# Two-layer cross-attention on eight cores: how the second layer's probabilities are turned, and how its work is ordered and banked

**Profile.** One profiled execution on the slowest core, in us unless ns is written; L12 is line 12 of the kernel. 1 busy time (PEld: TensorE's weight loads), 2 busy tenths in 40 slices (PEclk: granted clock), 3 DMA queues, 4 the chain that ended last, 5 costly groups with the idle time before them and its releaser, 6 DMA issues.

```text
span 99.4 us, 1643 instructions; the slowest of 8 cores (96.3 to 99.4 us)
## 1 busy us (share of the span) xinstructions
PE 86.2 (87%) x526; PEld 67.7 (68%) x526; DVE 59.8 (60%) x143; ACT 66.2 (67%) x213; POOL 48.1 (48%) x62
## 2 busy tenths in 40 slices
PE   5972999498769999999989999999999999999800
PEld 5952959195547977878965589855999649795800
DVE  1000013698956869659794978766777718358581
ACT  5020004899796998989899989967999788371100
POOL 5999000066950145968613994684055582503030
PEclk9999589999999999999999999999999999999998
DMA  1989899995100000000000000000000000000113
GB/s 26 225 133 337 162 242 364 385 309 187 53 0 0 3 3 0 0 0 7 0 0 0 0 0 0 0 7 3 0 3 0 0 0 0 7 0 0 49 56 106
DMA packets 5064, 6.63 MB, mean 67 GB/s; under 512 B 320, under 2 KB 3264, under 8 KB 5056
## 3 DMA queue, kind: packets, MB, share of 16 engines
q1 hardware_dynamic: 5056, 6.53, 22.9%
HBM read 6.00 MB, written 0.52 MB: 66 GB/s over the span
## 4 chain that ended last, share of the span: by engine, by line
PE 61%; DMA 13%; ACT 10%; issue 5%; DVE 4%; SPq 3%; POOLq 1%; DVEq 0%; POOL 0%
PE scores L789 14%; DMA wq_raw<-wq_dram 13%; PE acc L789 12%; PE job L789 9%; PE turned_main L936 8%; PE job L966 6%; PE job L996 2%; PE job L947 2%; PE job L949 2%; ACT pt_tail L406 2%; DVE keys_lo L637 2%; PE turned_main L789 2%; ACT keys_hi L406 2%; ACT v_tail_hi L406 1%; ACT exps L503 1%
## 5 line engine op out<-in xcount | busy, mean ns | idle before, releaser
L354 POOL TENSOR_TENSOR probs<-exps,inv_sums 128x512 f32<-128x512 f32 (+1 forms) x32 | 21.7, 702 | 20.9 <-DVE inv_sums L670 20.8
L503 ACT ACTIVATE exps<-scores,neg_max 128x154 f32<-128x154 f32 x64 | 24.2, 390 | 2.9 <-DVE neg_max L664 1.7
L664 DVE TENSOR_REDUCE neg_max<-scores 128x2 f32<-128x308 f32 x32 | 15.1, 476 | 6.8 <-PE scores L789 6.2
L360 POOL TENSOR_TENSOR cT_lo<-pt_main,cT_hi 128x512 fp32r<-128x512 f32 x4 | 5.1, 1277 | 16.6 <-ACT cT_hi L406 16.6
L503 ACT ACTIVATION_READ_ACCUMULATOR exps<-scores,neg_max 128x1 f32 x64 | 13.0, 204 | 0.0
L789 PE MATMUL scores<-keys_hi,qT_hi 128*128 128x308 f32 x32 | 11.6, 363 | 0.8 <-ACT exps L503 0.6
L789 PEld LDWEIGHTS scores<-keys_hi,qT_hi 128*128 128x128 f32 x32 | 6.1, 190 | 6.1 <-issue 3.4
L936 PE MATMUL turned_main<-ident,probs 128*128 128x128 f32 x64 | 9.8, 276 | 0.2 <-ACT pt_main L406 0.2
L789 PE MATMUL scores<-keys_lo,qT_hi 128*128 128x308 f32 x32 | 9.7, 304 | 0.0
L789 PE MATMUL scores<-keys_hi,qT_lo 128*128 128x308 f32 x32 | 9.7, 303 | 0.0
L936 PEld LDWEIGHTS turned_main<-ident,probs 128*128 128x128 f32 x64 | 7.4, 140 | 2.8 <-issue 2.0
(11 more groups left out here) (136 smaller groups left out, 214.2 us busy)
## 6 DMA issues: line engine op xcount, KB each, us to landing
pt_main<-wk_dram SPq DMA_DIRECT2D x2, 512.0 KB, 11.0
wq_raw<-wq_dram SPq DMA_DIRECT2D x2, 512.0 KB, 13.4
pt_main<-wv_dram SPq DMA_DIRECT2D x2, 512.0 KB, 12.4
wo_raw<-wo_dram SPq DMA_DIRECT2D x2, 512.0 KB, 13.5
x_cols<-xT_dram SPq DMA_DIRECT2D x1, 512.0 KB, 7.9
out_dram<-yT SPq DMA_DIRECT2D x4, 128.0 KB, 1.8
wk_s<-wk_dram SPq DMA_DIRECT2D x1, 256.0 KB, 3.2
wq_s<-wq0T_dram SPq DMA_DIRECT2D x1, 256.0 KB, 6.9
```

Source lines behind the costliest of these rows:

```text
L354: last = pool.tensor_tensor(dst, exps[:, s % RING, :, first:first + width], inv_sums[:, t, :].unsqueeze(2).broadcast_to([P, HG, width]), A ...
L360: return pool.tensor_tensor(dst, whole, hi.bitcast(F32), ALU.subtract)
L503: last = act.activation(exps[:, s % RING, h, :], bank_of("scores", s, pair)[:, a * J:(a + 1) * J], ACT.Exp, bias=neg_max[:, t, h:h + 1], a ...
L664: dve.tensor_reduce(neg_max[:, t, 2 * pair:2 * pair + 2], two, AX.X, ALU.max, negate=True)\
```

**Starting point.**

- time, median of 3 runs: 102.06 us (101.37 to 102.07)
- span of the profiled execution, slowest core: 99.4 us (the 8 cores: 96.3 to 99.4)
- PE (TensorE matmul) busy: 86.2 us, 87%
- ACT (ScalarE) busy: 66.2 us, 67%
- DVE (VectorE) busy: 59.8 us, 60%
- POOL (GpSimd) busy: 48.1 us, 48%
- DMA: 5064 packets, 6.63 MB
- chain that ended last: PE 61%, DMA 13%, ACT 10%, issue 5%, DVE 4%

**Task.**

```python
def reference(x, ctx, Wq0, Wk0, Wv0, W_Q, W_K, W_V, W_O, gamma, beta):     # x (4,1024,256), ctx (4,154,256)
    # layer 0: one head of 256
    q, k, v = x @ Wq0, ctx @ Wk0, ctx @ Wv0
    x = softmax(q @ k.T * 256 ** -0.5) @ v + x
    # layer 1: 16 heads of 64, W_Q, W_K, W_V (256,1024), W_O (1024,256)
    Qh, Kh, Vh = heads(x @ W_Q), heads(ctx @ W_K), heads(ctx @ W_V)
    scores = Qh @ Kh.T / 8 + triu(-1e9, k=1)          # (4,16,1024,154)
    out = merge(softmax(scores) @ Vh) @ W_O
    y = x + out
    return (y - mean(y)) * rsqrt(var(y) + 1e-5) * gamma + beta
```

**Change tried.** For groups 0 to 2 the probabilities are no longer turned by TensorE. VectorE transposes the 32x32 blocks of a step's 640 columns from SBUF to SBUF (`shuffle`), and when a group has its four tiles, 16 DMAs on SyncE's queue move the blocks between partitions, SBUF to SBUF (`move`). Group 3 is still transposed by TensorE and copied out. The attending of a group is one unit of eight plain fp32 matmuls for four heads (tails of 32 rows and 64 columns each, mains of 128 rows and 64 columns), in place of two pairs with fp32r tails and zero-padded value tails. The last group is attended as three tiles and one. The sums lie in three banks (two tiles, one tile, one tile), and moments, centring, scaling and store go tile by tile. The values' product is plain fp32 and no longer fp32r in three parts, so the splitting of `wv` and of the context falls away. All inputs but gamma and beta lie in one packed array, each piece contiguous by partition and loaded by one DMA each. The order lists of all engines are new, the eight banks are assigned by a list of their own, and matmuls of a product wait for each operand singly.

```diff
+SHUFFLED = 3
+RANGES = (((0, NT),), ((0, NT),), ((0, NT),), ((0, 3), (3, NT)))
+SUMS = ((0, 1), (2,), (3,))
+PACKED = (("first", KD * D + KD * JZ), ("wq0", KD * D), ("x0", KD * N // 2), ("x1", KD * N // 2), ("wv0", KD * D),
+          ("wk0h", KD * HALF), ("wq0h", KD * HALF), ("wk1h", KD * HALF), ("wv0h", KD * HALF), ("wv1h", KD * HALF),
+          ("mask", J), ("wq1h", KD * HALF), ("wo0h", PAIRS // 2 * D), ("wo1h", PAIRS // 2 * D))
 ORDERS = {
     "tensor": """
...
+        warm, keys0 0, keys0 1, mix 0, mix 1, scores0 0, scores0 2, scores0 3, scores0 1, values0_main,
+        values0_tail, turn0 0, turn0 1, turn0 2, turn0 3, keys 1, keys 0, y 0, y 1, keys 2, keys 3, queries 1,
+        queries 0, scores 0 1, queries 2, scores 0 0, scores 1 0, scores 1 1, scores 2 0, scores 3 0,
...
+        scores 11 0, scores 12 1, scores 12 0, scores 13 1, scores 13 0, attend 0 0, keep 0, scores 14 1,
+        keep 1, scores 14 0, scores 15 0, project 0 1, project 0 0, project 0 2, scores 15 1, project 1 0,
+        turn 12, project 1 1, project 1 2, attend 1 0, turn 13, turn 14, turn 15, project 2 2, project 2 1,
+        project 3 0, project 2 0, project 3 2, project 3 1, attend 3 1, attend 3 0, attend 2 0, keep 2,
...
     "scalar": """
...
+        keys0_out 1, mix_out 0, mix_out 1, exp0 0, exp0 3, exp0 2, exp0 1, values0_main_hi, values0_tail_hi,
+        turn0_main_hi, turn0_tail_hi, turn0_tail_again, keys_hi 1, keys_hi 0, y_hi 0, y_hi 1, keys_hi 2,
+        keys_hi 3, queries_hi 1, queries_hi 0, wq_hi 2, queries_hi 2, exp 0 1, exp 0 0, exp 1 1, exp 1 0,
...
     "vector": """
...
+        inverse 4, max 7 0, max 6 1, max 7 1, inverse 5, masked 8 0, masked 8 1, inverse 6, max 8 1, max 9 1,
+        max 8 0, inverse 7, shuffle 4, shuffle 5, shuffle 6, inverse 8, shuffle 7, queries_lo 7, max 10 1,
...
+            def move(g):
+                for t in range(NT):
+                    sp.wait_ge(*done("shuffle", g * NT + t))
+                for item in readers_before(g):
+                    sp.wait_ge(*done(*item))
+                for a in range(BLOCKS):
+                    for b in range(BLOCKS):
+                        sp.dma_start(pt[b * TR:(b + 1) * TR, g % 2, a], blocks[a * TR:(a + 1) * TR, g % 2, b])\
+                          .then_inc(moved[g], 16)
...
+            def shuffle(s):
+                g, t = divmod(s, NT)
+                dve.wait_ge(*done("norm", s))
...
+                dve.transpose(blocks[:, g % 2, :, t].rearrange("p b h n -> p h b n"),
+                              probs[:, s % RING, :].rearrange("p (h b n) -> p h b n", h=HG + 1, b=BLOCKS))\
+                   .then_inc(made["shuffle"], 1)
...
             def values(h):
-                pe.wait_ge(ctx_lo, 1)
-                pe.wait_ge(wv_lo, 2 * (h + 1))
+                pe.wait_ge(loaded[f"wv{h}h"], 16)
                 free_bank("values", h)
-                product(bank_of("values", h)[:, :], [tuple(c[:, k, :] for c in ctx_s) for k in range(KD)],
-                        [tuple(w[:, k, h * HALF:(h + 1) * HALF] for w in wv_parts) for k in range(KD)])\
-                    .then_inc(values_ready, 1)
+                whole(bank_of("values", h)[:, :], lambda k: ctx[:, k, 0:JM], lambda k: wv_s[:, h, k, :])\
+                    .then_inc(made["values"], 1)
...
+            def attend(g, r):
+                tiles = range_tiles(g, r)
+                n = (tiles.stop - tiles.start) * P
+                if g < SHUFFLED:
+                    pe.wait_ge(moved[g], 16 * BLOCKS * BLOCKS)
...
+                def turned(part, h):
+                    return pt[part, g % 2, :, tiles, h, :].rearrange("p b t n -> p t b n")
+
+                for h in range(HG):
+                    part, a = slice(h * TR, (h + 1) * TR), h % 2
+                    pe.matmul(rows[h // 2][pair_rows(a), 0:n], v_tail[part, g, :], turned(part, HG),
+                              start=True, stop=False, skip_group_check=True)
...
+                for h in range(HG):
+                    cols = slice((HG * g + h) * DK, (HG * g + h + 1) * DK)
+                    last = pe.matmul(rows[h // 2][pair_rows(h % 2), 0:n], v_main[:, cols], turned(slice(0, P), h),
+                                     start=False, stop=True, skip_group_check=True)
+                last.then_inc(made["attend"], 1)
```

More of the change, by code:

```diff
@@ L46 @@
 ORDERS = {
     "tensor": """
[L48 to L52, removed]
@@ new lines @@
+    "gpsimd": """
+        wq_lo 0, y_lo 0, y_lo 1, wq_hi 1, wq_lo 1, wq_lo 2, norm 0, norm 1, norm 2, norm 3, wq_lo 3, wo_lo 0,
+        norm 4, norm 5, norm 6, norm 7, norm 8, norm 9, norm 10, norm 11, norm 12, norm 13, norm 14, norm 15,
+        rstd 0, rstd 1, rstd 2, rstd 3""",
+    "sync": """
+        move 0, move 1, move 2, store 0, store 1, store 2, store 3""",
+}
+BANK_USERS = (
+    """keys0 0, values0_main, queries 1, scores 1 1, scores 3 1, scores 5 1, values 1, scores 10 1, attend 0 0 1,
+    attend 1 0 0, tail 3 1, attend 2 0 0""",
+    """scores0 2, turn0_main, y 0, queries 2, scores 5 0, scores 8 0, queries 6, scores 13 1, scores 14 0,
+    attend 1 0 1, attend 3 0 1""",
+    """values0_tail, keys 2, scores 1 0, scores 6 0, scores 7 0, queries 7, scores 12 0, acc 0""",
+    """scores0 3, y 1, scores 0 0, scores 4 0, values_tail, scores 8 1, scores 11 1, scores 14 1, tail 3 0,
+    attend 3 0 0""",
+    """mix 0, scores0 1, keys 3, scores 0 1, queries 3, values 0, scores 10 0, attend 0 0 0, turn 12, turn 15,
+    attend 3 1 0""",
+    """warm, mix 1, keys 0, queries 0, scores 2 0, scores 4 1, scores 6 1, scores 9 0, scores 13 0, scores 15 1,
+    turn 13, attend 2 0 1""",
+    """keys 1, scores 2 1, queries 4, scores 7 1, scores 11 0, scores 15 0, turn 14, attend 3 1 1, acc 2""",
+    """keys0 1, scores0 0, turn0_tail, scores 3 0, queries 5, scores 9 1, scores 12 1, acc 1""",
+)
@@ new lines, in listed, with places @@
+def listed(items):
+    return [(item.split()[0], *map(int, item.split()[1:])) for item in items.split(",")]
+ORDERS = {engine: listed(items) for engine, items in ORDERS.items()}
+BANK_USERS = [listed(users) for users in BANK_USERS]
+BANK_OF = {user: n for n, users in enumerate(BANK_USERS) for user in users}
+def places():
+    place = {}
+    for engine, items in ORDERS.items():
+        counts = {}
+        for item in items:
+            counts[item[0]] = counts.get(item[0], 0) + 1
+            place[item] = (engine, counts[item[0]])
+    return place
@@ L132, in bank_before, with range_of, sums_place, takers @@
     return users[at - 1] if at else None
-def cross_attention(nc, xT, ctxT, causal, wq0T, wk0, wv0, wq, wk, wv, wo, gamma, beta, out):
+def range_of(g, t):
+    return next(r for r, tiles in enumerate(RANGES[g]) if t in range(*tiles))
+def sums_place(t):
+    return next((n, tiles.index(t)) for n, tiles in enumerate(SUMS) if t in tiles)
+def takers(user):
+    kind, at = user[0], user[1:]
+    return {
+        "warm": lambda: (), "fill": lambda n: (),
+        "keys0": lambda m: (("keys0_out", m),), "mix": lambda m: (("mix_out", m),),
+        "values0_main": lambda: (("values0_main_lo",),), "values0_tail": lambda: (("values0_tail_lo",),),
+        "scores0": lambda t: (("exp0", t),),
+        "turn0_main": lambda: (("turn0_main_lo",),),
+        "turn0_tail": lambda: (("turn0_tail_lo",),),
+        "y": lambda m: (("y_add", m),),
+        "keys": lambda g: (("keys_lo", g),), "values": lambda h: (("values_out", h),),
+        "values_tail": lambda: (("values_tail_out",),), "queries": lambda p: (("queries_lo", p),),
+        "scores": lambda s, pair: (("exp", s, pair),),
+        "turn": lambda s: (("turned_out", s),), "tail": lambda g, r: (("tail_out", g, r),),
+        "attend": lambda g, r, pair: (("attend_lo", g, r, pair),),
+        "acc": lambda n: tuple(("centre", t) for t in SUMS[n]),
+    }[kind](*at)
+def readers_before(g):
+    if g == 0:
+        return tuple(("keys", other) for other in range(G))
+    if g == 1:
+        return ("values", 0), ("values", 1), ("values_tail",)
+    return (("attend", g - 2, len(RANGES[g - 2]) - 1),)
+def cross_attention(nc, packed, gamma, beta, out):
     es = ExitStack()
@@ L176, in cross_attention @@
         v_main = sb("v_main", [P, H * DK])
[L178 to L179 removed]
+        v_tail = sb("v_tail", [P, G, DK])
         qT = split("qT", [P, 4, N])
@@ L292, in cross_attention, with done, pair_rows, range_cols @@
+        def done(*item):
+            engine, count = place_of(*item)
+            return sems[engine, item[0]], count
+        def pair_rows(a):
+            return slice(a * DK, (a + 1) * DK)
+        def range_cols(g, r):
+            return slice(RANGES[g][r][0] * P, RANGES[g][r][1] * P)
+        def range_tiles(g, r):
+            return slice(*RANGES[g][r])
         out_v = out.rearrange("(t p) d -> t p d", p=P)
@@ L319, in _ @@
-            for n in range(2):
-                rows = slice(n * PAIRS // 2, (n + 1) * PAIRS // 2)
```

(139 more changed lines are left out.)

937 lines of the change are left out of this document (404 added, 533 removed), and 3 rows, old and new, of the table FIRST_BANKS.

**Estimate beforehand.** TensorE was taken to bound the second layer. Start 22 us, stretch 61 and end 4.5 summed to 87.5 us of span; with 2.7 us between span and time, about 90.5 us, range 86.5 to 96.

**After the run.** Change in run time: -13.6%.

| | before | after |
|---|---|---|
| median time | 102.06 us (101.37 to 102.12) | 88.50 us (87.63 to 90.68) |
| ratio, 95% interval | 1 | 0.864 (0.857 to 0.870) |
| profiled execution, span of the slowest core | 99.4 us | 87.0 us (this execution took 88.75) |
| first layer's values begin on TensorE, median of the 8 cores | 8.8 us | 10.4 us |
| first layer's mix begins on TensorE, median | 10.4 us | 6.2 us |

The rows from the first layer's values on are read from each core's timeline; the mix is the first layer's keys multiplied by its query weights, from which its scores are made.

What follows compares the result with a forecast made beforehand.

Steps and rivals of the forecast that it cites:

- The 2.7 us: Between span and measured time: 2.7 us, added to the predicted span of 87.5 us to give about 90.5 us.
- its terms for the stretch: TensorE, first queries to last matmul, 65.4 us: minus 6.6 for turns, minus about 2 waits, plus 3 to 4 fp32; about 61.
- The start: Before the first queries: wq's rounding off ScalarE's path and contiguous packets bring them at 21 to 23 us, not 28.7.
- TensorE's turns: Second layer's stretch: twelve turns leave TensorE, counted at 0.55 us a step, 6.6 us in all.
- Waits in the stretch: Around 32 to 35 us and between steps: some 5 us of waits; freer banks and shorter ScalarE list return about 2.
- Plain fp32 for values and tails: Values and attending's tails on TensorE: plain fp32 costs more TensorE time, an estimated 3 to 4 us.
- The step that failed outright: Moves of groups 0 and 1 between partitions: claimed to end long before they are read; no size given.
- The end: After TensorE's last matmul: one tile in place of two saves about 0.7 us, leaving 4.5 us.
- The rival: VectorE's shuffle three times as long, or holding up GpSimd: 20 us more on VectorE, about 104 us; chance of slower 0.05.

**Why the prediction came out right, and where its terms did not.**

The forecast was 90.5 us, 86.5 to 96, almost surely faster; measured were 88.5 us in place of 102.06, a ratio of 0.864 (0.857 to 0.870). The direction and its two parts were right, an earlier start of the second layer and less work for TensorE in it. That the sum came so close is in part luck: on the slowest core it expected 22 us of start, 61 of stretch (TensorE from the first queries to its last matmul), 4.5 of end and 2.7 between span and time, and measured were 19.2, 62.6, 5.2 and 1.75, so misses of -2.8, +1.6, +0.7 and -0.95 us largely cancelled. The 2.7 us set a median time against another execution's span; within one execution the two lie 1.7 to 1.9 us apart. Two of its sums were also rounded up: its terms for the stretch give 59.8 to 60.8 us and not 61, and its four terms 90.2.

**The main cause.** Of the 13.5 us that the median core's span lost, 8.0 came from the start: TensorE begins the queries at 19.2 us and no longer at 27.2. Some 5.4 us of it are won up to the first layer's product with its values, which begins at 15.3 us in place of 20.7: TensorE no longer does the first layer's values, for whose weights it waited until 8.8 us, ahead of the mix (the first layer's keys multiplied by its query weights, from which its scores are made), and ScalarE no longer rounds wq ahead of its first exponentials. With the rounding put back there alone, the queries began at 22.4 us and the kernel was 3.5% slower. With only the loads put back in rows they began 1.0 us later. With both put back and the values ahead of the mix they began at 26.9 us, and the kernel took 94.9 us (ratio 0.936); these values' place alone wasn't run. That the last figure is so near the old 27.2 is chance: this kernel loads the first layer's value weights later than the old one did, so its first layer was 2.2 us later than the old one, while the time behind it stayed 2.5 us shorter. So the orders of work are shown to carry the start of the new kernel; how the old one's 5.4 us divide among them is not.

The other 2.5 us of the start lie between the first layer's product and the queries, 4.0 us in place of 6.5. No run separated them. Part of them only moved: the product for the values' tails, 1.07 us of TensorE, stood ahead of the queries and now stands in the stretch.

The remaining 5.5 us of the 13.5 came from the stretch, 65.4 to 59.9 us. With the turns put back on TensorE it was 63.8 us (ratio 0.902).

**The start.** The prediction called it the larger term, by the load of wq at which ScalarE stood, and put the queries at 21 to 23 us. They came at 19.2, so the term is mis-sized by some 3 us. It had read the wait off the slowest core, where ScalarE's first exponential began 2.1 us after the first maximum was there; on the median core of the old kernel it was 0.4 us. And it did not count the mix, which stood behind the first layer's values and their load. With that order back in the new kernel, TensorE waited until 12.5 us on the slowest core and then ran at half clock, which the granted clock of 0.50 from 10 to 15 us shows; it was 0.66 in the kernel before and 1.00 in the new one. By "TensorE: Matmul & The Clock Gate" of the Trainium skill (Part 1: The HAM clock gate), the idle array falls to 1.2 GHz; the trace agrees, with 0.50 behind the waits.

**Order alone is not enough.** A similar reordering in the old kernel, with the values and the rounding of wq behind the first layer's scores and exponentials, made it 1.9% slower (0.6 to 3.1%). It brought the first exponential 3 us forward, but the scores ran at half clock and the values now stood ahead of the turns, so the first layer's product came at 21.0 us and no earlier than before (20.7). Behind it the queries took 7.9 us and no longer 6.5, with the rounding of wq now among ScalarE's work there. So this reordering doesn't bring the gain by itself. Which of the new kernel's other changes let it (no splitting of wv and of the context, the low parts of y on GpSimd, other places for the keys and the values' tails) was not separated, and no other reordering of the old kernel was tried.

**TensorE's turns.** Counted as 6.6 us by 0.55 us a step. Between a kernel with both turns and moves and one whose moves don't hold anything the stretch differed by 5.7 us. This term was right to a microsecond.

**Waits in the stretch.** The prediction took some 5 us of the 65.4 for waits and expected 2 of them back. TensorE's idle time in the old stretch was 1.0 us in all, on every core: pieces of the chain that lie on ScalarE are not idle time of TensorE. With the turns put back in the new kernel the idle time was 0.2 us and the stretch 1.6 us shorter than the old one; 0.8 us of that is idle time, and the other 0.8 us isn't separated.

**Plain fp32 for values and tails.** Said to cost 3 to 4 us, an estimate for which no row stood, it cost nothing. Half of the values took 1.31 and 1.42 us against 1.51 and 1.39 in three parts, and the attending of a group 2.89 us against 2.94 (twice 0.23 + 0.23 + 1.01).

**The step that failed outright** was that the moves of groups 0 and 1 end long before they are read. It had looked at bytes and landing, and not at the issuing. SyncE issues the 48 DMAs at 0.62 us each (median), and with a few slower ones a group took it 10.9 to 11.1 us on the slowest core. The moves of group 0 landed at 46.95 us there, 1.4 us before TensorE read them. Those of group 1 were issued from 45.7 to 56.8 us, the last landed at 60.0, and TensorE stood for 3.4 us and then took 4.34 us for 2.89 us of work at the lower clock. Some 1.6 us of this wait is the last landing, 3.74 us where 2.1 is the median; no run explains it. On the other cores TensorE stood 0 to 1.4 us for group 1, and 0.6 to 1.2 us for group 2. With four issues in place of sixteen, for the same bytes, none of these waits was left; all eight cores had a stretch of 58.1 us, 1.8 us less than the median of 59.9, and the kernel was 2.5% faster (2.2 us). "DMA: Bandwidth & Descriptors" of the Trainium skill (Rules for kernel authors) says that spreading DMAs over several issuing engines only saves the sequencer's issue time. Here that time is just what held the chain; no run tried a second queue.

**The end.** One tile in place of two was to save 0.7 us, and the end stayed at 5.3 to 5.4 us. On the slowest core TensorE's last matmul ends at 81.8 us, but VectorE first finishes the results of the tiles ahead in its list and begins the statistics of the last tile at 82.34, and that tile still goes through GpSimd twice.

**The rival.** A shuffle three times as long would have given 104 us. It took 821 ns, near the 0.85 us that the copy's row gave, and the normalising on GpSimd nearly kept its pace (mean 726 ns for its two forms, 702 before). The reserve was thin all the same: VectorE is 93 to 100% busy from 25 to 56 us.

The account of the stretch is then: 65.4 us before, less 1.6 as said under the waits, 63.8; less 5.7 for the turns, 58.1; plus 1.8 for the moves, 59.9.

**What to carry to other kernels.**

Many small DMAs cost their issuing engine's time, count times pitch, even where bytes and landing are cheap: compare that product with the time until the first reader. In engines with fixed lists, look for the item that waits for a late load and ask what stands behind it; but follow the gain to the next such item before counting it, since the old kernel's queries came 1.6 us later, not earlier, with the first one cleared. When TensorE waits, price the waits from its idle time, from the same work at both clocks, and over all cores, not from the chain of the slowest alone. When a run that puts the old parts back lands on the old number, check the steps on the way too: here two differences of over 2 us cancelled.

**What the runs showed of the hardware.**

VectorE's transpose of 32x32 blocks took 821 ns for 128x640 fp32 from SBUF to SBUF, 1.28 ns a column, where its copy of 128x512 out of PSUM took 681 ns, 1.33 ns a column. "VectorE: DVE Perf Modes" of the Trainium skill (The three transpose paths) says that this path transposes 32x32 blocks only; the kernel agrees, since it needs the DMAs to bring the blocks to their partitions.

A DMA of 32 partitions and 80 KB between SBUF partitions held SyncE's queue for 0.575 us (median of 48) and landed in 2.1 us (median). Twelve DMAs of 128 partitions and 320 KB, four times as large, held it for 0.586 us each (median) and landed in 3.1 us: four times the bytes changed the issue by 2%.

Four fp32 matmuls of 32 rows and 64 columns, each in rows of its own, took 1.02 us together for 512 moving columns, as much as two of 128 rows and 64 columns (1.01 us in the kernel before).
